# Four units of the second chunk are turned from rows read earlier instead of being loaded, and the units around the end of pass 1 change places

## The diff under test

Units 4 to 7 of strip 1 in segment 1 hold the rows that make groups 4 to 7 of chunk 1. The tensor engine now turns each of them (8 transposes of 128x128) just ahead of multiplying it, ScalarE copies the result into the last four groups of `own`, and these four units of chunk 1 are multiplied in segment 3 without a load. The four stand at places 1, 4, 7 and 9 of segment 1, and their groups behind places 1, 4, 7 and 10 of segment 3. Own groups 8 to 11 leave segment 3 and stand directly behind pass 1. The loads of own groups 12 to 15 now wait for the last of the four and are issued later.

```diff
+FAR_CHUNK, FAR_STRIP = 1, 1
+FAR_TILES = range(BLOCK * FAR_CHUNK, BLOCK * (FAR_CHUNK + 1))
+FAR_GROUPS = range(GROUPS // STRIPS * FAR_STRIP, GROUPS // STRIPS * (FAR_STRIP + 1))
+FAR_PLACES = (1, 4, 7, 9)
+FAR_EARLY = [(3, at) for at in (1, 4, 7, 10)]
...
-    early = len(OWN_EARLY)
-    units += [(DIFFUSE, 1, g) for g in range(early)]
-    units += [(DIFFUSE, 0, g) for g in range(early, GROUPS)]
-    units += [(DIFFUSE, 1, g) for g in range(early, GROUPS)]
+            if (f, at) in FAR_EARLY:
+                units.append((DIFFUSE, FAR_CHUNK, FAR_GROUPS[FAR_EARLY.index((f, at))]))
+
+    known = GROUPS - GROUPS // STRIPS
+    units += [(DIFFUSE, 0, g) for g in range(len(OWN_EARLY), known)]
+    units += [(DIFFUSE, 1, g) for g in range(known) if g not in FAR_GROUPS]
+    units += [(DIFFUSE, 0, g) for g in range(known, GROUPS)]
+    units += [(DIFFUSE, 1, g) for g in range(known, GROUPS)]
...
-OWN_EARLY = [(f, at) for f in (1, 2, 3) for at in (14, 18, 22, 26)]
+OWN_EARLY = [(f, at) for f in (1, 2) for at in (14, 18, 22, 26)]
...
-OWN_LOADS = {118: 12, 128: 13, 138: 14, 146: 15}
+OWN_LOADS = {130: 12, 135: 13, 141: 14, 147: 15}
...
+FAR = [AT[SPECTRUM, FAR_STRIP, i, FAR_STRIP] for i in FAR_TILES]
+FAR_LAG = 3
+FAR_BANKS = (2, 0, 2, 0)
...
-LOADED = [u for u, unit in enumerate(UNITS) if unit[0] != MESSAGE and not is_own(u)]
+LOADED = [u for u, unit in enumerate(UNITS) if unit[0] != MESSAGE and not is_own(u) and not is_far(u)]
...
+                for n in range(len(FAR)):          # ScalarE
+                    if FAR[n] + FAR_LAG == u:
+                        act.wait_ge(far_turned, n + 1)
+
+                        act.wait_ge(unit_used, SEG_END[0] + 1)
+                        act.wait_ge(h_ready, CHUNKS)
+                        nc.scalar.activation(*far_place(n), ACT.Copy).then_inc(far_kept, 1)
...
+                if u in FAR:                       # TensorE
+                    n = FAR.index(u)
+                    wait_source(pe, u)
+                    if n < 2:
+
+                        wait_kept(pe, len(KEEP_BANKS[0]))
+                    else:
+                        pe.wait_ge(far_kept, n - 1)
+                    for j in range(UNIT // P):
+                        last = nc.tensor.transpose(
+                            ps[:, FAR_BANKS[n] + j // BLOCK, j % BLOCK * P:(j % BLOCK + 1) * P],
+                            raw_of(u)[:, j * P:(j + 1) * P], ident[:, :])
+                    last.then_inc(far_turned, 1)
```

More of the change, by code:

```diff
@@ L75, in tile_order @@
 def tile_order(f):
[L77 to L82, removed]
+    if f == 0:
+        return list(range(TILES))
+    placed = {OWN_FROM + OWN_SPACE * i: i for i in range(BLOCK)}
+    if f == FAR_STRIP:
+        placed |= dict(zip(FAR_PLACES, FAR_TILES))
+    others = iter(i for i in range(TILES) if i not in placed.values())
+    return [placed[at] if at in placed else next(others) for at in range(TILES)]
 OWN_FROM, OWN_SPACE = 10, 5
 TILE_ORDER = [tile_order(f) for f in range(len(SEGMENTS))]
-OWN_EARLY = [(f, at) for f in (1, 2, 3) for at in (14, 18, 22, 26)]
+OWN_EARLY = [(f, at) for f in (1, 2) for at in (14, 18, 22, 26)]
 MESSAGES_IN = {3: 0, 4: 1, 5: 2, 6: 3}
@@ L95 @@
 H_END = SEG_END[-1]
+CHUNK_START = [min(AT[DIFFUSE, m, g] for g in range(GROUPS)) for m in range(CHUNKS)]
 CHUNK_END = [AT[DIFFUSE, m, GROUPS - 1] for m in range(CHUNKS)]
@@ L100 @@
 TURNED_STRIPS = STRIPS - 1
-OWN_LOADS = {118: 12, 128: 13, 138: 14, 146: 15}
+OWN_LOADS = {130: 12, 135: 13, 141: 14, 147: 15}
 KEPT = [u for u, unit in enumerate(UNITS) if unit[0] == SPECTRUM and unit[2] < BLOCK and unit[3] < TURNED_STRIPS]
 KEPT_BY_DVE = (1,)
+FAR = [AT[SPECTRUM, FAR_STRIP, i, FAR_STRIP] for i in FAR_TILES]
+FAR_LAG = 3
+FAR_BANKS = (2, 0, 2, 0)
+FAR_LAST = AT[DIFFUSE, FAR_CHUNK, FAR_GROUPS[-1]]
 KEEP_BANKS = ((2, 0, 6), (2,), (2,), (2,))
@@ L144, with is_far @@
 LO_SWITCH = H_END + 3
-LOADED = [u for u, unit in enumerate(UNITS) if unit[0] != MESSAGE and not is_own(u)]
+def is_far(u):
+    return UNITS[u][0] == DIFFUSE and UNITS[u][1] == FAR_CHUNK and UNITS[u][2] in FAR_GROUPS
+LOADED = [u for u, unit in enumerate(UNITS) if unit[0] != MESSAGE and not is_own(u) and not is_far(u)]
 NTH_LOADED = {u: n for n, u in enumerate(LOADED)}
@@ L341, in build_program @@
     own_turned = sem("own_turned")
+    far_turned = sem("far_turned")
+    far_kept = sem("far_kept")
     dve_kept = sem("dve_kept")
@@ L402, in build_program @@
     assert not WHOLE_TILES[-1]
+    far = own[:, -len(FAR_GROUPS):, :]
     def lo_of(u):
@@ L459, in source @@
             return own[:, PARTS * UNITS[u][1] + UNITS[u][2], :]
+        if is_far(u):
+            return far[:, UNITS[u][2] - FAR_GROUPS[0], :]
         return own[:, UNITS[u][2], :] if is_own(u) else raw_of(u)
@@ L488, in kept, with far_place @@
             ps[:, keep_bank(n):keep_bank(n) + PIECES, :].rearrange("p b (t n) -> p (b t) n", n=P)
+    def far_place(n):
+        return far.rearrange("p g (t n) -> p (g t) n", t=PIECES)[:, :, n * P:(n + 1) * P], \
+            ps[:, FAR_BANKS[n]:FAR_BANKS[n] + PIECES, :].rearrange("p b (t n) -> p (b t) n", n=P)
     def wait_source(eng, u):
@@ L496, in wait_source @@
             wait_own(eng, UNITS[u][2])
+        elif is_far(u):
+            eng.wait_ge(far_kept, len(FAR))
         else:
@@ L558, in _ @@
                     if g == min(OWN_LOADS.values()):
-                        sp.wait_ge(unit_used, SEG_END[0] + 1)
-                        sp.wait_ge(h_ready, CHUNKS)
+                        sp.wait_ge(unit_used, FAR_LAST + 1)
                     sp.dma_start(own[:, g, :], own_t[g - TURNED_STRIPS * GROUPS // STRIPS]).then_inc(own_here, 16)
@@ L571, in _ @@
                     continue
-                if is_own(u):
+                if is_own(u) or is_far(u):
                     continue
@@ L583, in _ @@
                         sp.wait_ge(own_turned, KEPT.index(before) + 1)
+                    if before in FAR:
+                        sp.wait_ge(far_turned, FAR.index(before) + 1)
                 if kind == SPECTRUM:
@@ L867, in pieces @@
                 tiles = [PIECES * b + i for i in range(PIECES)]
-                return [(a % 2, place(k, WHOLE_K), i, k == 0, k == TILES - 1) for i, k in enumerate(tiles)]
+                return [(a % 2, place(k, WHOLE_K), i, (u, i) == (CHUNK_START[a], 0), k == TILES - 1)
+                        for i, k in enumerate(tiles)]
             def unit(u):
@@ L888, in unit @@
                     pe.wait_ge(s_ready, bank + 1)
+                    if u == CHUNK_START[0]:
+                        pe.wait_ge(far_kept, len(FAR))
                     if a >= 2 and b == 0:
@@ L944, in _ @@
                         wait_kept(pe, before[-1])
+                    if u > FAR[0]:
+                        pe.wait_ge(far_kept, min(sum(k < u for k in FAR), len(FAR)))
                     for j in range(UNIT // P):
```

## The program it belongs to

```python
# x: 4096 x 128, adj: 4096 x 4096, float32
h = relu(layernorm(x))
x_spec = adj.T @ h                              # pass 1, "spectrum"
x = x + adj @ (exp(-evals * max(t, 1e-8))[:, None] * x_spec)   # pass 2, "diffuse"
h = relu(layernorm(x))
w = where(adj < 1, exp(-(1 / adj - 1) ** 2 / 0.5), 0)
out = x + w @ (h @ W + B)                       # pass 3, "message": a core's own 512 rows
```

## Where the time went without the edit

| what | us |
|---|---|
| time, median of 3 runs (434.62 to 435.02) | 434.74 |
| time of the profiled execution | 434.76 |
| its span, slowest core | 432.5 |
| tensor engine (PE) busy, 96% of the span | 415.2 |
| VectorE (DVE) busy, 83% | 358.7 |
| ScalarE (ACT) busy, 81% | 349.1 |

### One profiled run, no edit

One profiled execution on the slowest core, in us unless ns is written; L12 is line 12 of the kernel. 1 busy time (PEld: TensorE's weight loads), 2 busy tenths in 40 slices (PEclk: granted clock), 3 DMA queues, 4 the chain that ended last, 5 costly groups with the idle time before them and its releaser, 6 DMA issues.

```text
span 432.3 us, 7411 instructions; the slowest of 8 cores (429.3 to 432.5 us)
## 1 busy us (share of the span) xinstructions
PE 415.2 (96%) x1906; PEld 323.6 (75%) x1906; DVE 358.7 (83%) x507; ACT 349.1 (81%) x438; POOL 0.9 (0%) x9
## 2 busy tenths in 40 slices
PE   1999999999999999999999899999999999999997
PEld 1545667778888878887777587787878888787796
DVE  1547647998999997999998899988998989899931
ACT  2566657789999988989888798779999889989821
POOL 0000000000000000000000000000000000000000
PEclk9999999999999999999999999999999999999999
DMA  7999999999999999999999999999999999999000
GB/s 196 326 338 338 316 332 337 345 304 332 342 339 309 330 332 342 321 340 330 345 311 338 340 289 325 326 311 345 329 340 319 346 326 340 305 340 333 29 2 25
DMA packets 36760, 130.92 MB, mean 303 GB/s; under 512 B 4336, under 2 KB 4848, under 8 KB 36720
## 3 DMA queue, kind: packets, MB, share of 16 engines
q1 hardware_dynamic: 36720, 130.45, 91.7%
HBM read 130.17 MB, written 0.26 MB: 302 GB/s over the span
## 4 chain that ended last, share of the span: by engine, by line
PE 73%; DMA 13%; DVE 6%; issue 4%; ACT 3%; DVEq 0%; ACTq 0%; SPq 0%
PE ps L931 18%; PE ps L925 17%; PE ps L926 17%; PE ps L918 10%; DMA raw<-adj_nat 9%; PE ps L901 7%; DMA raw<-adj_t 3%; PE ps L946 2%; DVE s_lo L835 2%; DVE lo_slot L835 1%; DMA x<-x_in 1%; PE ps L858 1%; ACT hi L705 1%; DVE s_lo L795 1%; DVE own L829 1%
## 5 line engine op out<-in xcount | busy, mean ns | idle before, releaser
L705 ACT ACTIVATE hi<-raw 128x1024 fp32r<-128x1024 f32 x194 | 199.9, 1052 | 42.1 <-DMA raw<-adj_nat 22.1
L925 PE MATMUL ps<-hi,s_hi 128*128 128x512 f32 x240 | 97.8, 408 | 0.0
L926 PE MATMUL ps<-hi,s_lo 128*128 128x512 f32 x240 | 93.7, 390 | 0.0
L925 PE MATMUL ps<-hi,node_hi 128*128 128x512 f32 x214 | 89.1, 416 | 0.0
L835 DVE TENSOR_TENSOR lo_slot<-raw,hi 128x1024 fp32r<-128x1024 f32 x66 | 80.4, 1219 | 6.5 <-ACT hi L705 5.2
L926 PE MATMUL ps<-hi,node_lo 128*128 128x512 f32 x214 | 83.5, 390 | 0.0
L835 DVE TENSOR_TENSOR more_lo<-raw,hi 128x1024 fp32r<-128x1024 f32 x57 | 68.9, 1217 | 10.5 <-ACT hi L705 7.5
L925 PEld LDWEIGHTS ps<-hi,s_hi 128*128 128x128 f32 x240 | 45.1, 188 | 10.9 <-issue 2.0
L926 PEld LDWEIGHTS ps<-hi,s_lo 128*128 128x128 f32 x240 | 45.1, 188 | 10.4 <-issue 1.6
L835 DVE TENSOR_TENSOR s_lo<-raw,hi 128x1024 fp32r<-128x1024 f32 x36 | 43.9, 1220 | 6.2 <-ACT hi L705 4.6
L925 PEld LDWEIGHTS ps<-hi,node_hi 128*128 128x128 f32 x214 | 40.2, 188 | 10.6 <-issue 2.9
(11 more groups left out here) (75 smaller groups left out, 470.4 us busy)
## 6 DMA issues: line engine op xcount, KB each, us to landing
raw<-adj_nat SPq DMA_DIRECT2D x128, 512.0 KB, 11.9
raw<-adj_t SPq DMA_DIRECT2D x94, 512.0 KB, 14.3
more_raw<-adj_t SPq DMA_DIRECT2D x18, 512.0 KB, 14.5
own<-own_t SPq DMA_DIRECT2D x4, 512.0 KB, 13.4
x<-x_in SPq DMA_DIRECT2D x3, 512.0 KB, 11.8
x<-x_in SPq DMA_DIRECT2D x2, 256.0 KB, 6.4
out<-x SPq DMA_DIRECT2D x2, 128.0 KB, 1.7
w_sb<-w_in SPq DMA_DIRECT2D x1, 64.0 KB, 10.1
```

What stands on the lines that cost most here:

```text
L705: nc.scalar.activation(hi_of(u), source(u), ACT.Copy).then_inc(hi_done, 1)
L925: nc.tensor.matmul(ps[:, bank, :], still_hi[:, tile, :], moving, start=first, stop=False)
L926: nc.tensor.matmul(ps[:, bank, :], still_lo[:, tile, :], moving, start=False, stop=False)
```

## Measured

New time over old: 1.0028, so close to no change.

The kernel became a little slower. The ratio of the times after and before is 1.0028, 95% interval 1.0016 to 1.0040, which is 0.7 to 1.7 us more; the medians are 435.23 us after (22 runs) and 434.32 us before (22 runs). The forecast was 432.9 us.

What follows compares the result with a forecast made beforehand. PE (1.36 us per split unit) and loads (1.60 us per 512 KB) were taken as two close limits. 434.7 us, plus 0.7 for turnings and copies, minus 2.5 net gain around segment 3, gave 432.9 us, range 430.0 to 436.0.

Steps and rivals of the forecast that it cites:

- That 3 us of the 3.5 us of turnings would fill waits, leaving 0.5 to 1 us: Head of segment 1: four turnings add 3.5 us of PE, about 3 us filling load waits; 0.5 to 1 us charged.
- The four copies have room on ScalarE, busy 24.5 of 35 us: Head of segment 1: four added copies of about 1 us each on ScalarE, which is busy 24.5 of 35 us.
- The wait behind pass 1 would go with four own units there: Behind pass 1: most of 5 us lost between 180 and 260 us; four own units without loads should end it.
- Part of it would come back at the end of segment 3, leaving 2.5 us net: Segment 3: 21 loads in a row, about 54 us for 50 us of PE work, bring a wait; net gain 2.5 us.
- the 5 us: Between 180 and 260 us: about 75 of 80 us are work, 5 us are lost, most of them behind pass 1.
- The 6.4 us of DMA saved: Four loads removed, 2.1 MB, 6.4 us of DMA at 328 GB/s; 44 matrix loads instead of 48 to own group 12.
- The way to a slower time: Turnings delay PE fully, 3.5 us, as copies hold up `hi`; segment 3's end offsets the gain: about 437.5 us; slower 0.20.
- The dense end of segment 3: In the slower case, segment 3's end costs as much as the wait it replaces, clock drop included.
- The price of a turning: Head of segment 1: each of the four added turnings costs PE 0.87 us.

## Looking back

### Why the prediction was wrong

**Main cause.** The four turnings and their copies cost 2.7 us at the head of segment 1, and the rest of the change gives only 1.1 us over all executions (1.5 us in the two profiled ones, of which the one before was a slower one). With turnings and copies taken out of the changed kernel, the median span of its cores fell from 432.2 to 429.6 us; put alone into the kernel before, they raised it from 430.65 to 432.3 us. (Places in time are told below by units of the list: 29 to 48 is the head of segment 1, 136 to 144 the end of pass 1, 144 to 156 what follows it. A time between two units is that between the starts of their `lo` multiplications, the median of the eight cores.)

**That 3 us of the 3.5 us of turnings would fill waits, leaving 0.5 to 1 us.** This step failed, and it turned the sign: with 2.7 us in its place the sum would have given 434.9 us, no gain. The free time was mis-sized: it was taken as 3 us from one row, 57 to 92 us on one core, and a count of its 145 instructions at about 32 us. Of these, 114 are of split units (0.227 us each), 14 of whole units (0.43 us) and 17 are single transposes (0.109 us), about 33.8 us, so that this core lost about 1.2 us and not 3. By the starts of the units on eight cores, 1.8 us were lost at the head of segment 1 (30.63 us for 28.85 us of work). The turnings alone, without copies, made it 32.58 us: 1.55 us filled waits and 1.95 us were new.

**The four copies have room on ScalarE, busy 24.5 of 35 us.** They had no term of their own in the sum, and cost 0.73 us. A share of busy time does not tell what stands behind the added instruction in its queue: here it was the copy of the spectrum, for which TensorE waited 0.42 to 0.65 us on five of eight cores.

**The wait behind pass 1 would go with four own units there.** Right: from 232 to 256 us ScalarE has no wait for a load left on any core. That stretch (units 144 to 156) lost 3.6 us before and 1.4 us after, beside the 0.36 us of work that moved away. The prediction said that four units took 10 us there, half of that at a low clock. Three of the eight cores had the clock at 0.5 there, for 3.4 us and not 5; the other five had it at 1.00 and lost 2.8 us. The 1.4 us left go with a VectorE that is busy for 10.00 of 10 us and has two instructions of other work (1.29 and 1.22 us) ahead of the `lo` that TensorE waits for; the prediction had no such term.

**Part of it would come back at the end of segment 3, leaving 2.5 us net.** The mechanism was right, the size was not. The wait came where it was said to come, 1.6 us more from unit 136 to 144, and over all three stretches the net gain was 1.5 us (-0.56 + 1.59 - 2.49), and 1.1 us by the kernel without turnings and copies over all executions, not 2.5. Also, not all of the 5 us was a wait for loads: the 0.9 us around 198 us was a wait for VectorE's `lo`, and it went when a whole unit came to stand ahead of it. Issuing the loads of the own groups at units 141 to 150 took the wait at the end of segment 3 away to the last tenth (13.65 to 11.81 us) and made the changed kernel 1.6 us shorter, which is level with the kernel before. So an issue order, two 512 KB loads ahead of more urgent ones, cost as much as the whole difference.

**The 6.4 us of DMA saved.** They were not booked as a gain, and rightly: from unit 48 to 113 and behind unit 156 the times are alike in both kernels (96.07 and 96.06 us, 155.48 and 155.47 us), and TensorE is busy for 140 of 140 us from 260 us on. More than half of the saved bytes turned into idle DMA (share 0.84 to 0.92 from 180 to 205 us, where it was 0.97 to 1.01), as loads waited for slots there. Placing the units later moved the idle time to 205 to 228 us and did not bring it to use.

**The way to a slower time** was named as turnings that delay TensorE fully, 437.5 us. Its terms add up to 438.2 us (434.7 and 3.5), not 437.5. Turnings and copies did delay TensorE, by 2.7 us instead of 3.5, but most of it (1.95 us) was the turnings' own time; the copies gave 0.73 us, nearly all of it by holding up the copy of the spectrum and not `hi`. The dense end of segment 3 cost 1.6 us and not as much as the wait it replaced. The low clock went away with that wait: it was granted at 1.00 (2.4 GHz) on all eight cores from 19 to 430 us after.

**The price of a turning** was right: 0.87 us by the chain. The Trainium skill (TensorE: Matmul & The Clock Gate, Part 4: PE-mode transpose) gives about 275 ns for one 128x128 transpose of bf16 inside a kernel. The trace agrees for one instruction, here of float32, 270 to 273 ns, but eight in a row start about 0.109 us apart, so that a turning is 0.87 us. By the page's figure alone, eight one after another would be estimated at 2.2 us, and the sum would have come out too slow by 1.3 us for each.

### What to carry to other kernels

Where two limits lie within a few per cent of each other, a saved transfer is worth no more than the waits that it ends, while added work on the fuller engine is paid at once; size those waits by the starts of work items on all cores, not by a count of instructions in one window. When load-free work is moved, look at the order in which the remaining loads are issued: a load that is needed late but issued early takes its transfer time out of the one that is needed next. And an added instruction costs what stands behind it in its queue, however idle its engine is on average.

### What was not expected of the hardware

A delay of TensorE early in the kernel is not always kept: with turnings and copies put alone into the kernel before, 1.2 of 2.9 us came back 140 us later, for a reason that stays open; in the changed list nothing came back. Behind a wait of 1.7 us the clock fell to 0.5 for 3.4 us on three of eight cores, while three others waited as long there (1.68 to 1.72 us) and kept it. A profiled execution that holds such cores is not a typical one (431.3 us against 430.65 us by the median of its cores). The slowest of eight cores moves by 0.7 to 1.6 us between executions of one kernel (standard deviation) while the median of the eight moves by 0.3 to 0.6 us, so a difference of 1 us was seen far sooner in the latter. The DMA's rate in stretches of 23 us and more at a share of 1.00 was 315 to 340 GB/s with eight cores reading.
